# Third graph layer: turning and gathering each block of h in one 256-column matmul

**Profile.** How to read it: one execution, slowest core, us unless ns; L and a number is a source line. 1 busy time by engine, 2 the same in 40 slices (tenths; PEclk the granted TensorE clock), 3 DMA queues, 4 the chain that set the end, 5 groups by cost and what they waited for, 6 DMA issues and landing times.

```text
span 553.7 us, 8552 instructions
## 1 busy us (share of the span) xinstructions
PE 540.2 (98%) x2812; PEld 448.9 (81%) x2812; DVE 498.3 (90%) x481; ACT 425.6 (77%) x442; POOL 98.7 (18%) x69
## 2 busy tenths in 40 slices
PE   7999999999999999999999999999989999999998
PEld 6787888887788887788888888888977778888887
DVE  5799999988788878999999999999898989989996
ACT  5787888884287879788888888888855297887883
POOL 2034331000000003344344344310000000000000
PEclk9999999999999999999999999999999999999999
DMA  7999999996268886889899999999891479999910
GB/s 296 387 315 425 420 393 360 347 344 245 80 233 328 320 314 248 314 324 353 350 351 362 355 355 351 347 355 363 325 361 67 149 268 399 334 368 359 342 59 19
DMA packets 27545, 170.06 MB, mean 307 GB/s; under 512 B 4777, under 2 KB 5162, under 8 KB 7547
## 3 DMA queue, kind: packets, MB, share of 16 engines
q1 hardware_dynamic: 25986, 166.72, 79.2%
q10 hardware_dynamic: 1536, 3.04, 1.6%
HBM read 169.49 MB, written 0.26 MB: 307 GB/s over the span
## 4 chain that ended last, share of the span: by engine, by line
PE 85%; DVE 7%; ACT 2%; issue 1%; POOL 0%; DVEq 0%; ACTq 0%
PE pre L711 35%; PE y L711 33%; PE tp L737 5%; DVE w_lo L1175 3%; PE y L729 3%; PE pre L729 2%; PE wt L751 1%; ACT w_hi L414 1%; PE wt L978 1%; PE ms L764 1%; PE tp L744 1%; PE ms L729 1%; DVE st_halves L1116 0%; PE wt L774 0%; PE pre L1056 0%
## 5 line engine op out<-in xcount | busy, mean ns | idle before, releaser
L1175 DVE TENSOR_TENSOR w_lo<-raw,w_hi 128x2048 fp32r<-128x2048 f32 x145 | 340.1, 2369 | 24.4 <-ACT w_hi L414 23.5
L414 ACT ACTIVATE w_hi<-raw 128x2048 fp32r<-128x2048 f32 x152 | 287.8, 1916 | 0.5 <-issue 0.5
L487 ACT ACTIVATE hT_hi<-tp 128x512 fp32r<-128x512 f32 x66 | 39.5, 599 | 53.9 <-PE tp L737 53.7
L711 PE MATMUL pre<-w_hi,x_hi 128*128 128x512 f32 x292 | 79.3, 393 | 1.5 <-ACT x_hi L427 1.4
L711 PE MATMUL pre<-w_lo,x_hi 128*128 128x512 f32 x292 | 78.4, 390 | 0.0
L711 PE MATMUL pre<-w_hi,x_lo 128*128 128x512 f32 x292 | 78.3, 390 | 0.0
L711 PE MATMUL y<-w_hi,hT_hi 128*128 128x512 f32 x252 | 73.9, 415 | 0.0
L711 PE MATMUL y<-w_lo,hT_hi 128*128 128x512 f32 x252 | 68.1, 392 | 0.0
L711 PE MATMUL y<-w_hi,hT_lo 128*128 128x512 f32 x252 | 67.7, 390 | 0.0
L711 PEld LDWEIGHTS pre<-w_hi,x_hi 128*128 128x128 f32 x292 | 54.0, 188 | 14.9 <-issue 2.5
L711 PEld LDWEIGHTS pre<-w_lo,x_hi 128*128 128x128 f32 x292 | 54.6, 188 | 11.9 <-DVE w_lo L1175 0.4
(11 more groups left out here) (338 smaller groups left out, 512.4 us busy)
## 6 DMA issues: line engine op xcount, KB each, us to landing
raw<-in_chunks SPq DMA_DIRECT2D x156, 1024.0 KB, 5.0
bias_wide<-in_L_ffn_b SPq DMA_DIRECT2D x4, 256.0 KB, 11.8
bias_wide<-in_L_ffn_b ACTq DMA_DIRECT2D x4, 256.0 KB, 6.1
side<-in_L_gnn_emb ACTq DMA_DIRECT2D x1, 512.0 KB, 6.4
affine<-in_L_ffn_W SPq DMA_DIRECT2D x1, 512.0 KB, 6.4
side<-in_L_ffn_W SPq DMA_DIRECT2D x1, 512.0 KB, 11.0
affine<-in_L_gnn_ln_g ACTq DMA_DIRECT2D x2, 256.0 KB, 6.3
affine<-in_L_gnn_ln_b ACTq DMA_DIRECT2D x2, 256.0 KB, 8.1
```

Of the source, the lines that this page charges most:

```text
L414: act.activation(w_hi[:, g % SPLIT_SLOTS], raw[:, g % RAW_SLOTS], ACT.Copy).then_inc(w_hi_ready, 4)
L487: act.activation(hT_hi[:, (s - 1) % 2], tp[:].rearrange("p (c n) -> p c n", n=P), ACT.Copy).then_inc(hT_hi_ready, 1)
L711: last = pe.matmul(dst, xs[:, k], ws[:, k], start=start and i == 0, stop=stop and i == len(passes) - 1, skip_group_check=seeded)
L1175: dve.tensor_tensor(w_lo[:, i], raw[:, g % RAW_SLOTS], w_hi[:, i].bitcast(F32), ALU.subtract).then_inc(w_lo_ready, 4)
```

**Old kernel.**

| | before |
|---|---|
| median of 3 runs | 555.91 us |
| profiled execution | 555.43 us |
| its span | 553.7 us |
| TensorE (PE) busy | 540.2 us, 98% |
| VectorE (DVE) busy | 498.3 us, 90% |
| ScalarE (ACT) busy | 425.6 us, 77% |
| granted TensorE clock | 0.999 |
| PE's share of the chain that ended last | 85% |
| DMA | 170.06 MB, mean 307 GB/s |

**Task.**

```python
def sage_conv(h, W_l, b_l, W_r):
    aggr = jax.ops.segment_sum(h[src], dst, num_segments=n) * inv_deg
    return aggr @ W_l + b_l + h @ W_r
expert_outs = []
for e in range(NUM_EXPERTS):
    h = x
    for l in range(LAYERS):
        h = sage_conv(h, Wl[e, l], bl[e, l], Wr[e, l])
        h = jax.nn.relu(h)
    expert_outs.append(h)
...
out = jnp.sum(sel * top_v[:, :, None], axis=1)
```

**Change tried.** In the third layer, the identity and agg2 now lie side by side in one tile (`ident_agg`), and each 128x128 block of h (or XN) is multiplied once with both, 256 columns. The results of two blocks fill one bank as pairs, so both banks (`turned`) are used for a half each. The hi and lo copies go to paired buffers (`both_hi`, `both_lo`), half by half, before the rounding of the next weight chunks, where the copy of the gathered half came behind it in three of four steps. Apart from that, small tiles share space, and the zeros that open two banks come from `bias_hl`, which VectorE clears, in place of a tile that GpSimd cleared.

```diff
+        both_hi = sb("both_hi", [P, 2, KC, 2, P], F32R)
+        both_lo = sb("both_lo", [P, 2, KC, 2, P], F32R)
+        xagg = sb("xagg", [P, 2, KC, P], F32R)
+        ident_agg = sb("ident_agg", [P, 2, P])
+        turned_pairs = [bank_ap[:].rearrange("p (c k n) -> p c k n", k=2, n=P) for bank_ap in turned]
...
 ScalarE, third layer
                 if 1 <= s <= E4:
-                    act.wait_ge(sm("l2g_turned"), s)
-                    act.activation(hT_hi[:, (s - 1) % 2], tp[:].rearrange("p (c n) -> p c n", n=P), ACT.Copy).then_inc(
-                        sm("l2g_h_hi"), 1)
-                if s == 3:
-                    round_agg(s)
+                    for part in range(2):
+                        act.wait_ge(sm("l2g_turned"), 2 * (s - 1) + part + 1)
+                        act.activation(both_hi[:, (s - 1) % 2, 2 * part:2 * part + 2], turned_pairs[part], ACT.Copy).then_inc(
+                            sm("l2g_h_hi"), 1)
...
-                if 1 <= s <= E4 and s != 3:
-                    round_agg(s)
...
 TensorE, third layer
-            turn_x("l2g")
+            def turn_and_gather(src, part, done):
+
+                for c in range(2):
+                    col = (2 * part + c) * P
+                    last = pe.matmul(turned[part][:, 2 * c * P:2 * (c + 1) * P], src[:, col:col + P],
+                                     ident_agg[:].rearrange("p k n -> p (k n)"), start=True, stop=True)
+                last.then_inc(done, 1)
+
             pe.wait_ge(sm("agg2"), 1)
-            for c in range(KC):
-                last = pe.matmul(y[0][:, c * P:(c + 1) * P], XN[:, c * P:(c + 1) * P], agg2[:], start=True, stop=True)
-            last.then_inc(sm("l2g_xagg"), 1)
+            keep_clock(BRIDGE["l2g"])
+            for part in range(2):
+                pe.wait_ge(sm("xn"), half_of("xn", "l2g", part))
+                turn_and_gather(XN, part, sm("xt"))
...
-                    if s >= 2:
-                        pe.wait_ge(sm("l2g_h_lo"), s - 1)
-                        pe.wait_ge(sm("l2g_agg_lo"), s - 1)
-                    hs = h[:, (s - 1) % 2]
-                    turn(tp, hs, sm("l2g_turned"))
-                    for c in range(KC):
-                        last = pe.matmul(wt[0][:, c * P:(c + 1) * P], hs[:, c * P:(c + 1) * P], agg2[:], start=True,
-                                         stop=True)
-                    last.then_inc(sm("l2g_agg"), 1)
+                    if s == 1:
+                        pe.wait_ge(sm("l2g_xagglo"), 2)
+                    else:
+                        pe.wait_ge(sm("l2g_h_lo"), 2 * (s - 1))
+                    for part in range(2):
+                        turn_and_gather(h[:, (s - 1) % 2], part, sm("l2g_turned"))
```

More of the change, by code:

```diff
@@ L119, in half_of @@
     return 2 * (nth(stage, tag) - 1) + part + 1
-def agg_slot(e):
-    return 0 if e == 2 else 1
 def at(count, per, it):
@@ L167, in gnn_ffn_kernel @@
         b2 = sb("b2", [33, D])
-        brow = sb("brow", [65, D])
-        ones = sb("ones", [65, P])
+        brow = sb("brow", [97, D])
+        ones = sb("ones", [97, P])
         sel_all = sb("sel_all", [P, E8, P], F32R)
         iota_t = sb("iota_t", [P, P])
-        ident = sb("ident", [P, P])
+        ident_agg = sb("ident_agg", [P, 2, P])
         c_sd = sb("c_sd", [P, P])
@@ L175, in gnn_ffn_kernel @@
         agg1 = sb("agg1", [P, P])
-        agg2 = sb("agg2", [P, P])
         pen = sb("pen", [P, P], F32R)
@@ L191, in gnn_ffn_kernel @@
         l3b1 = sb("l3b1", [32, 1])
-        fT = sb("fT", [33, P])
         scal = sb("scal", [P, 3])
@@ L195, in gnn_ffn_kernel @@
         gates = sb("gates", [P, 16])
-        gT = sb("gT", [E8, P])
         row = sb("row", [P, 8, E8])
@@ L200, in gnn_ffn_kernel @@
         rstd = sb("rstd", [P, 2])
[L201 to L205, removed]
+        smalls = sb("smalls", [P, 4])
         src_hot = raw[:, RAW_SLOTS - 2].rearrange("p c n -> p (c n)").rearrange("p (k n) -> p k n", n=P)
@@ L210, in gnn_ffn_kernel @@
         weight_hot = affine[:].rearrange("p c n -> p (c n)").rearrange("p (k n) -> p k n", n=P)
+        ident, agg2 = ident_agg[:, 0], ident_agg[:, 1]
+        hT_hi, hT_lo = both_hi[:, :, :, 0], both_lo[:, :, :, 0]
+        aggT_hi, aggT_lo = both_hi[:, :, :, 1], both_lo[:, :, :, 1]
+        xagg_hi, xagg_lo = xagg[:, 0], xagg[:, 1]
+        sel_cols = ends[:, 0, 0:E8]
+        mhalf, half, warm = smalls[:, 0:1], smalls[0:16, 1:3], smalls[:, 3:4]
+        gT, fT = ones[0:E8, :], ones[0:33, :]
+        opener = bias_hl[0:1, 0:D // 2].bitcast(mybir.dt.bfloat16)
         diag = agg1
@@ L303, in early_loads @@
                     for i, name in enumerate(("L1_gnn_b1", "L1_gnn_b2")):
-                        small(brow[32 * i:32 * i + 1, :], A[name].rearrange("(a n) -> a n", a=1), "brow_in")
-                    small(brow[64:65, 0:E8 * H1], A["L1_ffn_b1"].rearrange("(a e) n -> a (e n)", a=1), "brow_in")
+                        small(brow[32 * i + 32:32 * i + 33, :], A[name].rearrange("(a n) -> a n", a=1), "brow_in")
+                    small(brow[96:97, 0:E8 * H1], A["L1_ffn_b1"].rearrange("(a e) n -> a (e n)", a=1), "brow_in")
                     small(affine[:, 0], A["L1_gnn_gamma"].partition_broadcast(P), "affine_l1")
@@ L352, in _ @@
                       allow_small_or_imprecise_dtypes=True).then_inc(sm("consts"), 1)
-            pool.memset(opener[:], 0.0).then_inc(sm("opener"), 1)
             def inv_std(tag):
@@ L366, in _ @@
             link(pool.memset(ones[:], 1.0))
-            link(pool.memset(fT[:], 1.0))
             link(pool.memset(half[:], 1.0))
@@ L423, in round_half, with copy_turned @@
                     w_hi_ready, 2)
-            def copy_turned(part, dst):
-                return act.activation(dst[:, 2 * part:2 * part + 2],
-                                      turned[part][:, 0:2 * P].rearrange("p (c n) -> p c n", n=P), ACT.Copy)
+            def copy_turned(part, dst, paired=False):
+                one = turned[part][:, 0:2 * P].rearrange("p (c n) -> p c n", n=P)
+                return act.activation(dst[:, 2 * part:2 * part + 2], turned_pairs[part][:, :, 0] if paired else one,
+                                      ACT.Copy)
             def plain_x(tag, ready):
@@ L433, in plain_x @@
                     act.wait_ge(sm(ready), half_of(ready, tag, part))
-                    copy_turned(part, XT).then_inc(sm("xt32"), 1)
+                    copy_turned(part, XT, tag == "l2g").then_inc(sm("xt32"), 1)
             def round_x(tag, plain):
@@ L439, in round_x @@
                     act.wait_ge(sm("xt"), half_of("xt", tag, part))
-                    copy_turned(part, x_hi).then_inc(sm("xhi"), 1)
+                    copy_turned(part, x_hi, tag == "l2g").then_inc(sm("xhi"), 1)
                 if plain:
                     plain_x(tag, "xlo")
-            def round_turned(ready, bank_ap, dst, done):
-                act.wait_ge(sm(ready), 1)
-                act.activation(dst, bank_ap[:].rearrange("p (c n) -> p c n", n=P), ACT.Copy).then_inc(sm(done), 1)
             def round_halves(ready, dst, done):
@@ L588, in _ @@
             round_x("l2g", True)
[L589 to L594, removed]
+            for part in range(2):
+                act.activation(xagg_hi[:, 2 * part:2 * part + 2], turned_pairs[part][:, :, 1], ACT.Copy).then_inc(
+                    sm("l2g_xagghi"), 1)
             g = G_L2G
@@ L863, in _ @@
             weighted_edges(range(HOTS_AHEAD, EC))
-            pe.wait_ge(sm("opener"), 1)
+            pe.wait_ge(sm("bias_zero"), 1)
             for bank_ap in pre:
-                pe.matmul(bank_ap[:], opener[0:1, 0:P], opener[0:1, :], start=True, stop=True).then_inc(
+                pe.matmul(bank_ap[:], opener[:, 0:P], opener[:, :], start=True, stop=True).then_inc(
                     sm("pre_opened"), 1)
@@ L904, in _ @@
             for bank_ap, cols in zip((pre[1], y[0]), COL_HALVES):
-                pe.matmul(bank_ap[:, 0:D // 2], ones[32:33, :], brow[32:33, cols], start=True, stop=False)
+                pe.matmul(bank_ap[:, 0:D // 2], ones[64:65, :], brow[64:65, cols], start=True, stop=False)
             pe.wait_ge(y_summed, L0F.summed + L0F.n // 2)
-            pe.matmul(pre[0][:], ones[0:1, :], brow[0:1, :], start=True, stop=False)
+            pe.matmul(pre[0][:], ones[32:33, :], brow[32:33, :], start=True, stop=False)
             pe.wait_ge(sm("agg1"), 1)
@@ L925, in _ @@
                            sm("l1g_left"), (sm("l1g_hThi"), 1))
-            pe.matmul(pre[0][:, 0:256], ones[64:65, :], brow[64:65, 0:256], start=True, stop=False)
+            pe.matmul(pre[0][:, 0:256], ones[96:97, :], brow[96:97, 0:256], start=True, stop=False)
             pe.wait_ge(sm("routers_in"), 64)
@@ L963, in _ @@
                     if s == 0:
-                        pe.wait_ge(sm("l2g_xagghi"), 1)
-                    product(g + 1, pre[s % 2][:], aggT_hi[:, 0], aggT_lo[:, 0], False, True, low=(sm("l2g_xagglo"), 1))
```

(46 more changed lines are left out.)

**Forecast.** The prediction took TensorE to bound the third layer's graph stage. Four h groups at 0.57 us more and XN at 0.39 made 2.67 us, added to 555.91 for 558.6 us, range 557.2 to 560.2.

**Outcome.** The kernel needs nearly the same time, 0.29% more.

| | before | after |
|---|---|---|
| median of 20 runs | 555.48 us | 557.04 us |
| ratio, 95% interval | | 1.0029 [1.0019, 1.0039] |
| profiled execution, its span | 555.43, 553.7 us | 557.37, 555.6 us |
| TensorE busy | 540.2 us | 543.4 us |
| third layer's graph stage | 53.66 us | 55.50 us |

The change makes the kernel 1.56 us slower, by the interval 1.1 to 2.2 us. The forecast was 2.67 us (558.6 us, range 557.2 to 560.2): right in direction, too large in size. It was added to 555.91 us, the median of three runs; over 20 runs the kernel before has 555.48.

The account below looks back on a forecast made before the run.

Parts of the forecast that it names:

- TensorE sets the pace of the stage: Third layer's graph stage: TensorE busy for all 53.66 us, VectorE 46.58, ScalarE 41.40; its gains or losses reach the end time.
- the copies and subtractions cost nothing: Third layer, ScalarE and VectorE: same sizes and number, only earlier, with 7 us and 12 us to spare; counted as nothing.
- a float32 record of 256 columns does not go at a float32r record's 0.12 us: Third-layer groups: at 0.12 us a record, 1.58 us would be saved, kernel 554.3 us; rows of the float32 shape spoke against it.
- A block costs 1.81 - 1.24 = 0.57 us more: Third layer, turning and gathering each h: 1.81 us after against 1.24 before, 0.57 more, counted four times.
- The 1.81 us: Price of a group after the change: eight float32 records of 256 columns, read from 142.27 to 144.08, 0.226 us each.
- The 1.24 us: Price of an h group before: four transposes and four 128-column matmuls, read from 171.57 to 172.81.
- XN's group was forecast at 0.39 us more: Third layer, turning and gathering XN: 1.81 us after against 1.42 before, 0.39 more, counted once.
- the 0.5% line: Whole kernel: 558.7 us, on which the forecast lay; faster 0.04, within 0.5% 0.47, slower 0.49.
- Slower by over 0.5%: Whole kernel: the outcome of a time beyond 558.7 us, given a chance of 0.49.

**Why the prediction was right in direction and too large.**

The main cause of the slower kernel is the identity's half of each 256-column matmul. A block was turned by one transpose record of 0.108 us and gathered by two float32 records of 0.111 us; now it takes two float32 records of 0.215 us. Over the four blocks of an h that is 1.72 us in place of 1.33. With all groups made separately again, and the paired buffers, the copy order and the shared tiles kept, the third layer's stage fell from 55.50 to 53.61 us (53.66 before) and the kernel took 555.89 us beside 555.72 for the kernel before.

- **That TensorE sets the pace of the stage, so that its time goes into the end one for one, was right.** With the blocks of each h multiplied twice, 32 records more, the stage grew by 6.94 us, 0.217 a record, and the kernel took 563.66 us beside 555.89 for the kernel before.
- **That the copies and subtractions cost nothing was right.** Made twice they left the stage at 55.49 us, though VectorE had 4.8 us more to do.
- **That a float32 record of 256 columns does not go at a float32r record's 0.12 us was right**: with float32r operands the matmuls of one h cost 0.48 us, with float32 ones 1.72. The Trainium skill's page "FP8 and Floating Point Precision", section "TensorE Precision Notes", has true FP32 as four passes through the array; the trace agrees in sum: two records of 0.215 us for 256 columns are 1,032 cycles at 2.4 GHz, four a column.
- **The step that failed is the size of a group: "A block costs 1.81 - 1.24 = 0.57 us more".** (A group is the turning and gathering of the four blocks of one h.) Both numbers were off, and the errors added up. The 1.81 us were read from eight records behind a wait. There the first record stands 0.29 us before the second, and the other seven are 0.217 apart. At a second such place, 1.83 us for eight, four transposes put between the wait and the records brought the eight to 1.72. The 1.24 us were read from the start of the transposes to the start of the bias matmul. That start shows only 0.03 us behind the start of the group's last record, so about 0.1 us of the group was left out. From end to end, in the chain of waits, the group had cost 1.33. The difference is 0.39 us, not 0.57; over four h groups that is 0.72 of the 0.83 us between the predicted 2.67 and the stage's 1.84.
- **The rest is small.** The four h groups together came to 1.38 us and not to 4 x 0.39 = 1.56, mostly since the product behind each took 5.45 us, where with separate matmuls it took 5.48 or 5.49. XN's group was forecast at 0.39 us more and measured 0.38, or 0.46 with only the h groups separate. That this term came out is partly luck: XN's group itself stands behind a wait (0.97 us for its first four records, 0.86 in an h group), so the price taken was right for it alone.
- **The range and the 0.5% line.** The forecast of 558.58 us lies 1.54 above the measured 557.04. The sum holds 0.83 of it. Another 0.43 is the base, 555.91 us from three runs where 20 give 555.48. The last 0.28 is the difference between the stage's 1.84 and the medians' 1.56. The range began at 557.2, above what was measured, since its width allowed for noise about the sum but not for a wrong reading of its largest term, used four times. "Slower by over 0.5%" at 0.49 hung on the same term; the kernel is 0.3% slower, within 0.5%, which had 0.47.

What is left open: the medians of 20 runs differ by 1.56 us where the stage differs by 1.84. The interval holds both. The times of both kernels fall into two groups, and within each the kernels differ by 1.4 to 1.5 us only. With 26 transposes in place of 14 at the very start of both, the difference was 1.73 us, which speaks against a gain elsewhere in the change but does not exclude one of a tenth or two. The first layer's opening moves by more than that between profiles with the same opening (22.6 to 25.0 us for the next layer's first turn), so where the 0.3 us come back is not shown.

**What to carry to other kernels.**

Before two matmuls with one stationary block are merged, count what each half costs alone: a transpose with the identity may be one record where the same columns inside a float32 matmul are two, so merging saves instructions and adds time. Price a group on a queue that never idles from its records' pitch in the middle of a run, or from end to end in the chain of waits. A start-to-start distance to a matmul of another size can leave out a part of the last record, 0.09 us of 1.33 here. A row behind a wait can be longer by about 0.1 us; here the first weight load started with its record or 0.03 us ahead, where inside a run it started 0.23 us ahead. When one term, used several times, makes 2.28 of 2.67 us, read it from two places before narrowing the range.

**What the runs showed of the hardware that was not expected.**

The opening ran at two paces in executions of the same kernel: 16 matmuls of 128 columns in 3.28 or in 2.05 us, 1.2 us apart by the next layer. The granted clock reads 1.00, the 2.4 GHz level, in the stretch from 0 to 8 us in both traces, so that the slow pace is the clock's lower level (1.2 GHz) is argued from the pitch alone: two transposes stand 0.43 us from the next two in the one trace and 0.22 in the other. With 26 transposes ahead of the first data in place of 14, the pitch fell from 0.22 to 0.108 us within the run of transposes itself, with nothing but transposes before it, and most executions had the shorter time. The Trainium skill's page "TensorE: Matmul & The Clock Gate", section "What's actually happening", says that the throttled state is the default, that activity releases the throttle, and that the moment varies from run to run; the runs agree, with 10 of 11 under 555.0 us where 26 transposes stood and 7 of 29 where 14 did.
